# Attention with its column items moved, the output copied by ScalarE and the maxima split on TensorE

### Which function is being tuned?

```python
x = x + lru(layernorm(x))                         # x: 4 x 1024 x 128
xn = rmsnorm(x)
q, k, v = (xn @ w.T for w in (wq, wk, wv))        # 16 heads of 8
probs = softmax(q @ k.T / sqrt(8))                # 1024 x 1024 per head and batch
h = x + (probs @ v) @ wo.T
logits = rmsnorm(h) @ gate_w.T                    # 8 experts, the best two
out = h + sum_e(weight_e * w2[e] @ (silu(w1[e] @ hn) * (w3[e] @ hn)))
```

### What was edited?

Items go directly behind the two first row products of a group, ahead of its second column; the second row tile is finished ahead of the fourth column. The turned output is an item too: it lands in the column ring, ScalarE copies it to `o_raw`, and a division follows once for each four quads: reciprocal on VectorE, product on GpSimd (for the last batch on VectorE). VectorE no longer splits the maxima: TensorE turns their upper halves as bf16, and turns the full value less the upper half with a negated identity. The parts now stand at rows 0 and 32 of the turned tile, and are placed by four DMAs in place of two. Front steps "prefix" and "totals" get groups of their own, and "logits" loses a product of `flat13` whose result nothing reads.

```diff
-        mpart = sb("mpart", [P, 2, MAX_PARTS, HQ // 2, 4], BF16)
-        mtr = sb("mtr", [HQ * 4 * MAX_PARTS, P], BF16)
+        mtr = sb("mtr", [32 + 4 * HQ, P], BF16)
+        minus16 = sb("minus16", [P, P], BF16)
+        o_raw = sb("o_raw", [P, 2, 4, NH, HD + 1])
+        o_den = sb("o_den", [P, 2, 4, NH])
...
-        FRONT_AT = {t: ((2 * t + 4, 7), (2 * t + 4, 9), (2 * t + 5, 3), (2 * t + 5, 5), (2 * t + 5, 9), (2 * t + 5, 9))
+        FRONT_AT = {t: ((2 * t + 4, 7), (2 * t + 4, 9), (2 * t + 5, 3), (2 * t + 5, 6), (2 * t + 5, 9), (2 * t + 5, 11))
                     for t in range(4)}
-        FRONT_AT[4] = ((12, 4), (12, 6), (12, 12), (12, 13), (13, 1), (13, 1))
+        FRONT_AT[4] = ((12, 4), (12, 6), (12, 12), (12, 14), (13, 1), (13, 3))
...
             put(q, TURN, ("m_own", None))
+            if q >= 1:
+                put(q, 2, ("o_late", None))
             if q + 1 < QUADS:
                 put(q, 8 + TURN, ("m_next", None))
+                put(q, 10, ("o_own", None))
...
             def place_maxima(slot, half):
 
                 for par in range(2):
-                    r = par * ODD
-                    sp.dma_start(
-                        qpack[r:r + MAX_PARTS, slot, half, :, :].rearrange("p a q -> p (a q)"),
-                        mtr[16 * par:16 * par + 16, :]).then_inc(m_placed, 16)
+                    for part in range(MAX_PARTS):
+                        r = par * ODD + part
+                        sp.dma_start(
+                            qpack[r:r + 1, slot, half, :, :].rearrange("p a q -> p (a q)"),
+                            mtr[32 * part + 8 * par:32 * part + 8 * par + 8, :]).then_inc(m_placed, 16)
...
+            def divide_o(batch):
+
+                gp.wait_ge(den_ready, batch + 1)
+                for half in range(2):
+                    gp.tensor_tensor(att[:, batch, half * 4:half * 4 + 4, :].rearrange("p t (h d) -> p (t h) d", d=HD),
+                                     o_raw[:, half, :, :, 0:HD].rearrange("p t h d -> p (t h) d"),
+                                     o_den[:, half, :, :].rearrange("p t h -> p (t h)").unsqueeze(2)
+                                     .to_broadcast([P, 4 * NH, HD]), ALU.mult).then_inc(att_ready, 1)
...
+                if name in ("o_own", "o_late"):
...
+                    ins = act.activation(o_raw[:, half, :, quad % NQ * HQ:quad % NQ * HQ + HQ, :],
+                                         src.rearrange("p (t h c) -> p t h c", t=4, c=VW)[:, :, :, 0:HD + 1], ACT.Copy)
...
                     act.activation(prob[:, v % RING, :], bank(col_bank(pos)), ACT.Exp).then_inc(col_free, 1)
+                    if v == 4 * g:
+                        for name, t in EXTRA[q].get(g, ()):
+                            col_copy(name, q, t)
+                            if name == "totals":
+                                shares(t)
                 if g == 8:
                     save_o(UNITS * q, 0)
-                for name, t in EXTRA[q].get(g, ()):
-                    col_copy(name, q, t)
-                    if name == "totals":
-                        shares(t)
...
+            def invert(batch):
+
+                dve.wait_ge(col_free, item_pos("o_late", batch * NQ + NQ) + 1)
+                if batch:
+                    dve.wait_ge(att_ready, 2 * batch)
+                dve.reciprocal(o_den[:, :, :, :].rearrange("p f t h -> p (f t h)"),
+                               o_raw[:, :, :, :, HD].rearrange("p f t h -> p (f t h)")).then_inc(den_ready, 1)
...
                 maxima(PAIRS - 2, PAIRS, base)
-                split_maxima(1, base + (pair_pos(PAIRS - 1) + 1), own)
+                if quad and quad % NQ == 0:
+                    invert(quad // NQ - 1)
                 if not last:
-                    maxima(0, 14, following)
-                    finish_o(quad, 0, base + (O_OWN + 1), row_banks(O_OWN), own + 1)
-                    maxima(14, 16, following)
-                    split_maxima(0, following + (pair_pos(15) + 1), own + 2)
+                    dve.wait_ge(col_full, item_pos("m_next", quad - 1) + 1 if quad else 1)
+                    maxima(0, 16, following)
+                    dve.wait_ge(col_full, item_pos("m_own", quad) + 1)
                     maxima(16, PAIRS - 2, following)
-                    finish_o(quad, 1, following + (O_LATE + 1), row_banks(O_LATE), own + 3)
...
             def turn_maxima(job, pos):
-                pe.wait_ge(m_split, job + 1)
+                pe.wait_ge(row_free, PAIRS * (job // 2) + PAIRS // 2 * (job % 2 + 1))
                 free_col(pos)
-                pe.matmul(ps[0:HQ * 4 * MAX_PARTS, col_bank(pos), 0:P],
-                          mpart[:, :, :, :, :].rearrange("p a b c t -> p (a b c t)"),
-                          ident16[:, :], start=True, stop=True).then_inc(col_full, 1)
+                full = nmax[:, job % 2, :, :, :].rearrange("p a b t -> p (a b t)")
+                high = full.bitcast(BF16).rearrange("p (n two) -> p n two", two=2)[:, :, 1]
+                left = ps[32:32 + 4 * HQ, col_bank(pos), 0:P]
+                pe.matmul(ps[0:4 * HQ, col_bank(pos), 0:P], high, ident16[:, :], start=True, stop=True)
+                pe.matmul(left, full, ident[:, :], start=True, stop=False, skip_group_check=True)
+                pe.matmul(left, high, minus16[:, :], start=False, stop=True, skip_group_check=True).then_inc(col_full, 1)
...
-                        pe.wait_ge(row_free, (t // 2 * NQ + NQ) * ROW_ITEMS + O_LATE + 1)
+                        pe.wait_ge(att_ready, t + 1)
...
-                    if not late:
-                        pe.matmul(out[:, HALF // 2:HALF], ident[:, :], flat13[:, 0:HALF // 2],
-                                  start=True, stop=True, skip_group_check=True)
...
                 row(0, 0)
                 score_col(4 * g, q)
                 row(0, 1)
+                for name, t in EXTRA[q].get(g, ()):
+                    if name in ("o_own", "o_late"):
+                        pos = item_pos(name, q)
+                        free_col(pos)
+                        turn_o(job - ("o_own", "o_late").index(name), col_bank(pos)).then_inc(col_full, 1)
+                    elif name in ("m_own", "m_next"):
+                        turn_maxima(job + ("m_own", "m_next").index(name) + 1, item_pos(name, q))
+                    else:
+                        col_item(name, t, q)
                 score_col(4 * g + 1, q)
                 score_col(4 * g + 2, q)
...
                 row(1, 0)
+                row(1, 1)
                 score_col(4 * g + 3, q)
-                row(1, 1)
```

More of the change, by code:

```diff
@@ L229, in build_program @@
         pv_done = sem("pv_done")
-        m_split, m_placed = sem("m_split"), sem("m_placed")
+        m_placed = sem("m_placed")
         o_saved = sem("o_saved")
+        den_ready, att_ready = sem("den_ready"), sem("att_ready")
         zeros, zero_out = sem("zeros"), sem("zero_out")
@@ L270, in build_program @@
         PACK = 16 * 6
-        ROW_ITEMS = PAIRS + 2
-        COL_ITEMS = UNITS + 2
-        ROW_SKEW = LEAD - 1
+        ROW_ITEMS = PAIRS
         PV_BANK = 7
[L279 to L289, removed]
         FRONT_STEPS = ("turn_a", "project", "turn_h", "logits", "prefix", "totals")
-        FRONT_AT = {t: ((2 * t + 4, 7), (2 * t + 4, 9), (2 * t + 5, 3), (2 * t + 5, 5), (2 * t + 5, 9), (2 * t + 5, 9))
+        FRONT_AT = {t: ((2 * t + 4, 7), (2 * t + 4, 9), (2 * t + 5, 3), (2 * t + 5, 6), (2 * t + 5, 9), (2 * t + 5, 11))
                     for t in range(4)}
-        FRONT_AT[4] = ((12, 4), (12, 6), (12, 12), (12, 13), (13, 1), (13, 1))
+        FRONT_AT[4] = ((12, 4), (12, 6), (12, 12), (12, 14), (13, 1), (13, 3))
         FRONT_AT[EARLY] = ((QUADS - 1, 12), (QUADS - 1, 13))
-        FRONT_AT[5] = ((12, 14), (13, 0), (13, 8), (13, 10), (13, 14), (13, 14))
+        FRONT_AT[5] = ((12, 15), (13, 0), (13, 8), (13, 11), (13, 14), (13, 15))
         EXTRA = [{} for _ in range(QUADS)]
@@ L312, in col_pos @@
         def col_pos(v, q):
-            return 1 + sum(ITEMS[:q]) + v + sum(len(names) for g, names in EXTRA[q].items() if g < v // HQ)
+            return 1 + sum(ITEMS[:q]) + v + sum(len(names) for g, names in EXTRA[q].items() if HQ * g < v)
         def item_pos(name, q, t=None):
@@ L319, in item_pos @@
                 if (name, t) in names:
-                    return col_pos(4 * g + 3, q) + 1 + names.index((name, t))
+                    return col_pos(4 * g, q) + 1 + names.index((name, t))
         def front_pos(name, t):
@@ L326, in build_program @@
         LAST_ROWS = (QUADS - 1) * ROW_ITEMS
-        O_LAST = LAST_ROWS + pair_pos(PAIRS - 1) + 1
+        O_LAST = LAST_ROWS + PAIRS
         FINAL_BANK = 6
@@ L335, in row_unit @@
             half, pair, qt, par = p // 16, p % 16 // 8, p % 8 // 2, p % 2
-            first = (6 - 2 * (p % 2)) if opening and p < 16 else row_banks(pair_pos(p, opening))
+            first = (6 - 2 * (p % 2)) if opening and p < 16 else row_banks(p)
             return half, pair, qt, par, first
```

(53 more changed lines are left out.)

### What did one profiled run look like?

How to read it: one execution, slowest core, us unless ns; L and a number is a source line. 1 busy time by engine, 2 the same in 40 slices (tenths; PEclk the granted TensorE clock), 3 DMA queues, 4 the chain that set the end, 5 groups by cost and what they waited for, 6 DMA issues and landing times.

```text
span 1005.2 us, 18290 instructions
## 1 busy us (share of the span) xinstructions
PE 866.6 (86%) x5968; PEld 361.4 (36%) x5968; DVE 854.8 (85%) x1463; ACT 690.4 (69%) x1471; POOL 400.7 (40%) x621
## 2 busy tenths in 40 slices
PE   0377788999999999999999999999999999989990
PEld 0155541222222223222222222222322246688990
DVE  4978889999999998988999898898799976768663
ACT  2614313888888888888888888888788875555660
POOL 7224441011010153533615443363577503346774
PEclk9789996999999999999999999999999999999995
DMA  9997643011000110100100010110101021122346
GB/s 312 387 366 192 166 110 89 9 26 29 13 25 10 32 25 9 46 9 26 39 25 25 9 46 10 33 46 10 24 31 37 18 49 50 44 61 68 109 145 198
DMA packets 60830, 74.34 MB, mean 74 GB/s; under 512 B 9153, under 2 KB 39105, under 8 KB 60353
## 3 DMA queue, kind: packets, MB, share of 16 engines
q1 hardware_dynamic: 53936, 62.93, 21.3%
q0 software_dynamic: 4608, 9.58, 2.8%
q10 hardware_dynamic: 2192, 0.66, 0.3%
HBM read 28.09 MB, written 44.79 MB: 73 GB/s over the span
## 4 chain that ended last, share of the span: by engine, by line
PE 57%; DVE 24%; ACT 8%; issue 6%; POOL 3%; ACTq 1%; DMA 1%; POOLq 0%; DVEq 0%; SPq 0%
PE ps L1634 20%; DVE nmax L1203 12%; PE ps L1624 9%; PE ps L1522 8%; ACT prob L961 7%; PE ps L1736 7%; PE ps L1752 3%; PE ps L1511 3%; PE ps L1697 2%; DVE wk L1153 1%; POOL by_token L810 1%; PE ps L1657 1%; ACTq L836 1%; PE ps L1716 1%; POOL by_expert_rows L731 1%
## 5 line engine op out<-in xcount | busy, mean ns | idle before, releaser
L1203 DVE TENSOR_REDUCE nmax<-ps 128x1 f32<-128x1024 f32 x512 | 601.7, 1218 | 43.9 <-PE ps L1522 39.4
L961 ACT ACTIVATE prob<-ps 128x512 f32<-128x512 f32 x1024 | 529.6, 603 | 90.5 <-PE ps L1624 88.7
L1522 PE MATMUL ps<-packs 50*128 50x512 bf16 x1024 | 343.0, 389 | 9.7 <-DVE nmax L1203 5.6
L1624 PE MATMUL ps<-packs 50*128 50x512 bf16 x1024 | 312.0, 384 | 30.5 <-ACT prob L961 21.1
L1634 PE MATMUL ps<-prob,vpad 128*32 128x512 f32 x2048 | 273.6, 606 | 0.0
L1522 PEld LDWEIGHTS ps<-packs 50*128 50x128 bf16 x1024 | 74.8, 94 | 240.0 <-DVE nmax L1203 184.7
L1624 PEld LDWEIGHTS ps<-packs 50*128 50x128 bf16 x1024 | 76.0, 94 | 145.2 <-ACT prob L961 94.5
L544 POOL MEMSET packs<- 2x2048 bf16 x32 | 57.5, 1796 | 170.8 <-PE ps L1624 169.7
L810 POOL DMA_INDIRECT by_token<-wk,vall x80 | 79.7, 996 | 95.8 <-DVE wk L1293 61.2
L1736 PE MATMUL ps<-ws 128*128 128x128 f32 x640 | 87.2, 280 | 2.9 <-DVE ws L1313 2.1
L1736 PEld LDWEIGHTS ps<-ws 128*128 128x128 f32 x640 | 78.6, 193 | 8.7 <-issue 7.0
(11 more groups left out here) (300 smaller groups left out, 858.1 us busy)
## 6 DMA issues: line engine op xcount, KB each, us to landing
by_expert_rows<-prob SPq DMA_DIRECT2D x4, 5016.0 KB, 37.0
packs<-k_parts SPq DMA_DIRECT2D x32, 192.0 KB, 3.5
packs<-q_parts SPq DMA_DIRECT2D x64, 96.0 KB, 3.0
vall<-by_expert_rows SPq DMA_DIRECT2D x80, 66.0 KB
packs<-by_token SPq DMA_DIRECT2D x8, 512.0 KB, 5.4
w<-w_t SPq DMA_DIRECT2D x3, 1024.0 KB, 10.7
q_parts<-front SPq DMA_DIRECT2D x16, 192.0 KB, 3.0
k_parts<-front SPq DMA_DIRECT2D x16, 192.0 KB, 3.4
```

The lines of the kernel that those rows point to most:

```text
L961: act.activation(prob[:, v % RING, :], bank(col_bank(pos)), ACT.Exp).then_inc(col_free, 1)
L1203: dve.tensor_reduce(nmax[:, half, par, pair, qt:qt + 1], bank(first, 2), AX_X, ALU.max, negate=True).then_inc(row_free, 1)
L1522: ins = pe.matmul(bank(first + kh), qpack[r:r + ROWS, slot, half, pair, qt * P:(qt + 1) * P], kpack[r:r + ROWS, slot, pair, kh * HALF:(kh ...
L1624: pe.matmul(bank(col_bank(pos)), kpack[r:r + ROWS, slot, head // 2, kt * P:(kt + 1) * P], qpack[r:r + ROWS, slot, half, head // 2, :], sta ...
```

### How long did it take before?

| | |
|---|---|
| time, median of 3 runs | 1009.41 us (1009.03 to 1011.13) |
| the profiled execution | 1006.91 us, span 1005.2 us |
| PE busy | 866.6 us (86%) |
| DVE busy | 854.8 us (85%) |
| ACT busy | 690.4 us (69%) |
| POOL busy | 400.7 us (40%) |
| chain that ended last | PE 57%, DVE 24%, ACT 8%, issue 6% |
| 200 to 400 us, busy | PE 190.56, DVE 190.00, ACT 168.95 us, granted clock 1.00 |

### What was expected?

The prediction took two nearly balanced loops, TensorE with ScalarE at 2.40 us and VectorE at 2.37, as the bound. It summed 1009.4 + 7 - 3 + 1 + 2 to about 1015 us, took 1013, range 998 to 1021.

### Faster or slower?

Run time went up by 0.98%.

The changed kernel takes 1019.69 us (median of 9 runs, 1015.62 to 1020.84); the kernel before, in the same series, 1009.01 us (10 runs, 1007.12 to 1011.13). The ratio is 1.0098, 95% interval 1.0083 to 1.0113: slower by 1%. The profiled execution took 1021.57 us, its span 1019.5 us.

The account below looks back on a forecast made before the run.

Parts of the forecast that it names:

- Two nearly balanced loops: Attention stage: products with V start 2.40 us apart by TensorE and ScalarE, VectorE alone needs 2.37; VectorE's gain lies behind.
- A half takes 20.5 us: Attention stage: eight groups of 2.40, 0.28 for the output's save, 1.0 of items; was 20.24, 7 us more over 31.
- The term for the output group: Group with the turned output and its ScalarE copy, in each half: about 0.7 us more.
- The maxima group: Group with the turning of the maxima, in each half: about 0.3 us more.
- the forecast of 1.0 us of items per half: Attention stage: items add 1.0 us to each half, beside eight groups of 2.40 and 0.28 for the output's save.
- Logits give back 3 us: Front steps: the smaller logits item saves an estimated 3 us over five blocks.
- prefix and totals cost 1: Front steps: prefix and totals in groups of their own cost 1 us.
- The last front block stalls TensorE about 2 us: Last front block, in the group where VectorE still inverts and GpSimd then divides: TensorE stalls about 2 us.
- The sum, 1013 us: Whole kernel: 1009.4 + 7 - 3 + 1 + 2, given as about 1015, taken as 1013 since item estimates are high.
- The way to the other side: Turning and copy hide in TensorE's wait for VectorE: item group 0.4, maxima group nothing, half 19.9, kernel about 1000 us; faster 0.28.

### Why the time came out this way

The change made the kernel 1.0% slower (1009.01 to 1019.69 us). The main cause is TensorE waiting twice for GpSimd's work on the MoE's front, in quads 12 and 13: 2.16 us for the new division of the attention output, which had been placed in the same group as its user, and 5.39 us for the norm of block 5, since the step that starts GpSimd's chain had been put two groups later and the step that needs its end stands earlier in its group. Behind each wait TensorE ran some microseconds at half clock. The two quads lose 10.0 us in the profiles. With five entries moved in the table that gives each front step its group, and all else of the change kept, the kernel took 1009.15 us, level with before (ratio 0.9991, 0.9980 to 1.0003); with the four that concern the second wait alone, 1012.95 us.

The prediction, point by point:

- *Two nearly balanced loops, 2.40 us by TensorE and ScalarE, 2.37 by VectorE, so that relieving VectorE buys nothing.* That relief buys nothing is shown: with every maximum cut to half its keys VectorE idled 1.11 us in each group, and a plain quad took 40.41 us, as without the cut. VectorE was relieved of about 1 us per half and the half went from 20.24 to 20.21 us. That the 2.40 us are a loop through TensorE and ScalarE, and not TensorE's work alone, was argued and not shown: TensorE was busy 202.04 of the 204 us from 187 to 391 us in the changed kernel (its ends are modelled), and no run lightened either of the two engines.
- *A half takes 20.5 us, 7 us more over 31 halves.* This is the step that failed: in place of a quarter of a microsecond more, a half is 0.03 us shorter in plain quads. The term for the output group was taken as 0.7 us from the copy of a whole bank; its copy reads 144 columns, takes 0.29 us, and the group costs 0.49. The maxima group cost 0.26 where 0.3 was said. Against the forecast of 1.0 us of items per half stand 0.75 measured, and the kernel before paid as much: 0.65 us for the output and 0.11 for the maxima.
- *Logits give back 3 us, prefix and totals cost 1,* so 2 us less over five blocks. Of the right size together: the quads 4 to 11, which hold four of the blocks, are 1.9 us shorter, 1.3 of it beyond the 0.07 us that a plain quad gained. The two terms were not measured apart.
- *The last front block stalls TensorE about 2 us, for VectorE's reciprocal and GpSimd's division.* Right: 2.16 us, and 3.2 us of quad 12 with what followed, by the run that also put this item one group later (quad 12 in 47.1 us for 50.3). It was called the last block; it is block 4 of the six that is placed there.
- *The second wait was not seen.* The prediction looked at prefix and totals as the price of an item on TensorE, 1 us, and not at what they release. Totals starts a chain on GpSimd that takes 17 us to the end of the norm (733.9 to 750.75), and the user of its end was left in group 8. That is 6.5 us in quad 13. Putting totals back alone cut the wait to 2.82 us (1017.85 us); with the items at the end of their groups it stayed 5.27 us, since both ends of the chain moved alike.
- *The sum, 1013 us.* The terms 1009.4 + 7 - 3 + 1 + 2 give 1016.4, and not about 1015, and the terms of a half give 20.48 us, which over 31 halves is 7.4 us more, where 7 was taken. The direction was luck in the main, by a term that wasn't there: 7 us over all halves were forecast and did not come, and 10 us came from two places, of which only the first was foreseen. The measured loss is larger than the forecast by the second wait.
- *What the parts of the change were worth* was not foreseen either. With the items back behind the products with V and all else kept, the attention stage outside quads 12 and 13 was 6.0 us longer; with the front steps in the groups of before as well, the two waits were gone and the whole stage took 709.7 us for 707.1 before. So the output by ScalarE and the split by TensorE lost 2.6 us there, the items' new place in the group gave more than that back, and the two waits took it away.
- *The way to the other side, 1000 us by items hidden in TensorE's wait.* Half of it happened: output groups were cheaper than forecast (0.49 us for the 0.7 forecast), but a maxima group was not free (0.26 us), and the groups without an item kept their 2.40 us.

By the Trainium skill, page "Perfetto Trace Analysis", section "Identifying the Most-Contended Engine", VectorE, ScalarE and GpSimd are judged by their occupancy and TensorE by its useful work and its weight loads rather than by matmul busy time, and the most contended engine is to be optimized first. By that rule VectorE was a fair target: in the kernel before it was busy 190.00 us of the 200 from 200 to 400 us, ScalarE 168.95 and TensorE's weight loads 50.64, beside 190.56 of matmuls. The changed kernel with halved maxima shows that VectorE wasn't what set the pace there; here the measurement decides, and other work of nearly the same length, 2.40 us for 2.37, was the bound.

On the clock, the rows show the granted clock, on average over each stretch, at 0.97 from 650 to 700 and from 700 to 750 us and at 0.92 from 750 to 800 us, around and behind the waits, and at 1.00 in the same stretches of the kernel without them. The Trainium skill's page "TensorE: Matmul & The Clock Gate", section "What's actually happening", has two levels, 1.2 and 2.4 GHz, with the lower one after idleness; the traces agree, in that eight products with V took 1.93 us right behind the 5.39 us of idle time, and 1.06 at full clock.

What stays open: in the profile of the changed kernel the stage behind attention is 2.7 us longer than before (129.5 for 126.8 us) with one more short stretch at half clock, and the stage ahead of it 3.7 us longer, with two such stretches more. Most variants show the same, though only one profile of the kernel before is there to compare with, and it is of a lucky execution: 1006.91 us, where the median is 1009.01, at a mean granted clock of 0.968, which only four of 23 other executions of that kernel reached (the rest 0.964 to 0.967). Executions of one kernel do differ in this: the profiled one with halved maxima ran at 0.966 and 1008.35 us, without the two stretches at the start, and its five others at 0.960 to 0.964 and 1012.31 to 1014.22 us. How much of the 6.4 us is left to the change, no run here tells. It is also why in the profiles the kernel without the waits is not 2.9 us faster than before, as its attention stage is.

### What carries over to other kernels?

Before relieving the busiest engine, time what else each round needs of the other engines: when that is as long, the relief buys nothing, and halving the engine's work in one run shows that at once. When a small item is moved in a schedule, price what it releases as well as the slot that it takes: follow its result through the slower engine to the next user, and move the user by as much. A place that was harmless for eight quads can still be wrong in the two where the blocks lie closer together, so read the schedule at its tightest spot, not in its steady part.

### What did the runs show of the hardware?

A copy from PSUM by ScalarE took 0.29 us for 128x144 and 0.60 us for 128x512. An item's price in the loop is not that of its copy alone: the output's copy of 0.29 us stood in a group 0.49 us longer than a plain one, the maxima's of 0.27 us in one 0.26 us longer. An idle TensorE costs more than the idle time: 2.16 us of wait made quad 12 3.2 us longer, and 5.39 us made quad 13 7.1 us longer, by the runs that moved the waits away. A wait of 1.09 us at the first place, in the run with halved maxima, left the granted clock at 1.00 from 650 to 700 us, where 2.16 us had brought it to 0.97. The split of the maxima on TensorE (one bf16 product, one of f32 in two passes, one bf16 with the negated identity) held the next columns up by 0.38 us in the trace (245.42 to 245.80 us), where turning two ready parts had held them up by 0.15 (538.50 to 538.65 us before).
